# Experts' weights loaded as 112 and 15 rows, norms' scaling moved from GpSimd to VectorE, and new orders of work

## The edit

The experts' rows 0 to 126, one DMA of 127 rows before, come as two of 112 and 15 rows, and the copies of row 127 go to 128 partitions instead of 127; the same holds for the gate's weights (one DMA of 128 rows). The waits for the experts' loads count one DMA more. For the layernorms and RMS norms the scaling and the addition of epsilon (or the maximum with it) go from GpSimd to VectorE, GpSimd keeps the power -0.5. All four orders are new; among others `weS` comes earlier in GpSimd's list, and in `weH` ScalarE rounds the experts' weights earlier.

```diff
@@ TENSOR, its last lines
-    low 0 0 4   low 0 1 5   high 0 2 3   high 0 3 7   l2T 2 0 4   low 1 3 2   low 1 2 5   gate 2 0 4   low 1 1 2
-    gateT 2 0 4   low 1 0 6   high 1 3 3   high 1 1 5   high 1 2 7   high 1 0 6   l2T 3 0 2   low 2 2 4   gate 3 0 7
-    low 2 3 0   low 2 1 1   gateT 3 0 4   low 2 0 7   high 2 1 5   high 2 2 0   high 2 3 6   high 2 0 4   low 3 2 7
-    low 3 3 1   high 3 2 0   high 3 3 2   low 3 0 1   low 3 1 3   high 3 1 4   high 3 0 5
+    proj 3 0 01   low 0 1 2   denT 3 0 3   low 0 0 4   l2T 2 0 5   high 1 2 2   low 1 3 6   high 1 0 7   high 1 3 3
+    gate 2 0 0   low 1 2 1   high 1 1 0   low 1 1 6   gateT 2 0 4   low 1 0 5   high 2 3 1   high 2 2 2   l2T 3 0 3
+    low 2 2 6   low 2 3 5   gate 3 0 3   low 2 1 4   gateT 3 0 3   low 2 0 5   high 2 1 0   high 2 0 6   low 3 3 3
+    low 3 2 7   high 3 3 1   low 3 1 2   high 3 2 3   low 3 0 7   high 3 0 0   high 3 1 2
@@ GPSIMD, the lines with weS
-    rq 3 0   xbo 1 0   xbo 0 0   rstd1 6 0   rstd1 7 0   rstd1 4 0   rstd1 5 0   rq 2 0   e01 0 0   e23 0 0   rq 4 0
-    rq 5 0   weS 0 0   e01 1 0   e23 1 0   xbo 2 0   wgS 0 0   rstd2 0 0   rq 6 0   rq 7 0   e01 2 0   e23 2 0
+    ctx_rk 0 0   wgS 0 0   rq 3 0   rstd1 5 0   rq 2 0   rstd1 6 0   rstd1 4 0   e01 0 0   weS 0 0   e23 0 0   rstd1 7 0
+    xbo 2 0   rq 4 0   rq 5 0   e23 1 0   xbo 1 0   e01 1 0   rstd2 0 0   rq 6 0   rq 7 0   e23 2 0   weL 0 0   xbo 3 0
...
-        We_last = sb("We_last", [P - 1, E, C])
+        We_last = sb("We_last", [P, E, C])
...
-            sp.dma_start(Wg_sb[:], Wg[0:P - 1]).then_inc(Wg_in, 16)
-            sp.dma_start(Wg_last[:], Wg[P - 1:P].to_broadcast([P - 1, E])).then_inc(Wg_in, 16)
+            sp.dma_start(Wg_sb[:], Wg).then_inc(Wg_in, 16)
+            sp.dma_start(Wg_last[:], Wg[P - 1:P].to_broadcast([P, E])).then_inc(Wg_in, 16)
             sp.wait_ge(Wg_zeroed, 2)
             sp.dma_start(WgS[P - 1:P, 0:E], row(bg)).then_inc(bg_in, 16)
-            sp.dma_start(We_sb[0:P - 1], We[:, 0:P - 1].rearrange("e h o -> h e o")).then_inc(We_in, 16)
-            sp.dma_start(We_last[:], We[:, P - 1:P].rearrange("e h o -> h e o").to_broadcast([P - 1, E, C])).then_inc(We_in, 16)
+            for r in (slice(0, P - 16), slice(P - 16, P - 1)):
+                sp.dma_start(We_sb[r], We[:, r].rearrange("e h o -> h e o")).then_inc(We_in, 16)
+            sp.dma_start(We_last[:], We[:, P - 1:P].rearrange("e h o -> h e o").to_broadcast([P, E, C])).then_inc(We_in, 16)
             sp.dma_start(We_sb[P - 1:P], be.rearrange("(a e) o -> a e o", a=1)).then_inc(We_in, 16)
...
             def rstd1_(p, n):
...
-                step(pool.tensor_scalar(var1[:, b, a:e], mv1[:, b, a:e, 1], 1.0 + LN_EPS, LN_EPS * LN_EPS, ALU.mult, ALU.add))
                 pool.tensor_tensor(rstd1[:, b, a:e], var1[:, b, a:e], half[:, 0:e - a], ALU.pow).then_inc(rstd1_made, 1)
...
             def rq_(p, n):
...
-                step(pool.tensor_scalar(msq[:, b, a:e], ssq[:, b, a:e], 1.0 / D, RMS_EPS * RMS_EPS, ALU.mult, ALU.max))
                 pool.tensor_tensor(rqk[:, b, a:e], msq[:, b, a:e],
...
             def weS_(p, n):
 
-                pool.wait_ge(We_in, 48)
-                pool.tensor_tensor(We_sb[0:P - 1], We_sb[0:P - 1], We_last[:], ALU.subtract).then_inc(WeS_made, 1)
+                pool.wait_ge(We_in, 64)
+                pool.tensor_tensor(We_sb[0:P - 1], We_sb[0:P - 1], We_last[0:P - 1], ALU.subtract).then_inc(WeS_made, 1)
...
             def stats1_(p, n):
...
-                last.then_inc(mv1_made, 1)
+                dve.wait_ge(dve_step, step(last))
+                dve.tensor_scalar(var1[:, b, a:e], mv1[:, b, a:e, 1], 1.0 + LN_EPS, LN_EPS * LN_EPS, ALU.mult,
+                                  ALU.add).then_inc(mv1_made, 1)
...
             def ssq_(p, n):
...
-                dve.tensor_reduce(ssq[:, b, a:e], qksq[:, p % 2].rearrange("p t (g d) -> p t g d", d=D), AX.X,
-                                  ALU.add).then_inc(ssq_made, 1)
+                dve.wait_ge(dve_step, step(dve.tensor_reduce(ssq[:, b, a:e], qksq[:, p % 2].rearrange("p t (g d) -> p t g d", d=D),
+                                                             AX.X, ALU.add)))
+                dve.tensor_scalar(msq[:, b, a:e], ssq[:, b, a:e], 1.0 / D, RMS_EPS * RMS_EPS, ALU.mult,
+                                  ALU.max).then_inc(ssq_made, 1)
```

More of the change, by code:

```diff
@@ L27 @@
 TENSOR = """
[L28 to L37, removed]
@@ L38 @@
-    gateT 1 0 5   low 0 3 6   value 3 4 -   den 3 0 7   proj 3 0 01   denT 3 0 7   high 0 0 2   low 0 2 3   high 0 1 6
-    low 0 0 4   low 0 1 5   high 0 2 3   high 0 3 7   l2T 2 0 4   low 1 3 2   low 1 2 5   gate 2 0 4   low 1 1 2
-    gateT 2 0 4   low 1 0 6   high 1 3 3   high 1 1 5   high 1 2 7   high 1 0 6   l2T 3 0 2   low 2 2 4   gate 3 0 7
-    low 2 3 0   low 2 1 1   gateT 3 0 4   low 2 0 7   high 2 1 5   high 2 2 0   high 2 3 6   high 2 0 4   low 3 2 7
-    low 3 3 1   high 3 2 0   high 3 3 2   low 3 0 1   low 3 1 3   high 3 1 4   high 3 0 5
+    xT 0 0 0   weights 0 0 1   weights2 0 0 2   qkv 0 0 01   xT 1 0 3   ctxT 0 0 4   qkv 1 0 67   xT 3 0 2   ckv 0 0 45
@@ new lines @@
+    qkv 3 0 23   qkT 0 0 0   xT 2 0 1   qkT 1 0 1   qkv 2 0 67   maskT 0 0 4   ckT 0 0 5   score 0 0 01   score 0 1 45
+    score 0 2 23   qkT 3 0 0   value 0 0 1   score 0 3 45   value 0 1 -   qkT 2 0 2   score 0 4 67   value 0 2 -
+    xT 6 0 3   xT 4 0 4   value 0 3 -   score 1 3 23   xT 5 0 0   score 1 1 45   value 0 4 -   score 1 0 23
+    score 1 2 45   qkv 4 0 67   qkv 5 0 23   den 0 0 0   value 1 0 1   proj 0 0 45   value 1 1 -   denT 0 0 0
+    score 1 4 67   value 1 2 -   qkT 5 0 2   value 1 3 -   xT 7 0 3   value 1 4 -   qkT 4 0 0   qkv 6 0 23   qkv 7 0 45
@@ new lines @@
+    score 2 2 01   den 1 0 6   score 2 1 01   score 2 3 67   score 2 0 23   qkT 6 0 0   l2T 0 0 1   proj 1 0 45
+    qkT 7 0 6   value 2 0 7   score 2 4 23   value 2 1 -   denT 1 0 0   gate 0 0 1   value 2 2 -   score 3 4 23
+    value 2 3 -   score 3 0 01   score 3 1 23   gateT 0 0 6   score 3 2 45   high 0 3 0   value 2 4 -   low 0 3 1
+    l2T 1 0 4   high 0 2 5   den 2 0 6   proj 2 0 47   value 3 0 6   denT 2 0 2   gate 1 0 3   value 3 1 -   high 0 0 3
+    gateT 1 0 5   score 3 3 01   value 3 2 -   high 0 1 2   value 3 3 -   low 0 2 4   value 3 4 -   den 3 0 5
@@ L43 @@
+    proj 3 0 01   low 0 1 2   denT 3 0 3   low 0 0 4   l2T 2 0 5   high 1 2 2   low 1 3 6   high 1 0 7   high 1 3 3
+    gate 2 0 0   low 1 2 1   high 1 1 0   low 1 1 6   gateT 2 0 4   low 1 0 5   high 2 3 1   high 2 2 2   l2T 3 0 3
+    low 2 2 6   low 2 3 5   gate 3 0 3   low 2 1 4   gateT 3 0 3   low 2 0 5   high 2 1 0   high 2 0 6   low 3 3 3
+    low 3 2 7   high 3 3 1   low 3 1 2   high 3 2 3   low 3 0 7   high 3 0 0   high 3 1 2
 """
 SCALAR = """
-    weights 0 0   lnT 0 0   weights2 0 0   lnT 1 0   sq 0 0   ctxT 0 0   sq 1 0   lnT 3 0   v 0 0   v 1 0   csq 0 0
@@ L46 @@
[L46 to L50, removed]
@@ L51 @@
-    gexp 1 0   dens 3 0   scale 0 3   scale 0 2   scale 0 0   scale 0 1   l2H 2 0   scale 1 3   gs 2 0   scale 1 2
-    scale 1 0   gexp 2 0   scale 1 1   l2H 3 0   scale 2 2   gs 3 0   scale 2 3   gexp 3 0   scale 2 0   scale 2 1
-    scale 3 2   scale 3 3   scale 3 0   scale 3 1
+    lnT 0 0   weights 0 0   sq 0 0   lnT 1 0   v 0 0   weights2 0 0   ctxT 0 0   sq 1 0   lnT 3 0   cv 0 0   csq 0 0
+    v 1 0   lnT 2 0   sq 3 0   qkH 1 0   qkH 0 0   ckH 0 0   v 3 0   sq 2 0   v 2 0   exp 0 0   exp 0 1   exp 0 2
@@ new lines @@
+    qkH 3 0   exp 0 3   qkH 2 0   exp 0 4   lnT 6 0   lnT 4 0   exp 1 3   exp 1 1   lnT 5 0   exp 1 0   oT 0 0   sq 4 0
+    exp 1 2   sq 5 0   v 4 0   weH 0 0   dens 0 0   v 5 0   exp 1 4   qkH 5 0   lnT 7 0   oT 1 0   qkH 4 0   sq 6 0
+    sq 7 0   exp 2 2   v 6 0   dens 1 0   v 7 0   exp 2 1   exp 2 3   exp 2 0   l2H 0 0   qkH 6 0   qkH 7 0   exp 2 4
+    gs 0 0   exp 3 4   exp 3 0   exp 3 2   gexp 0 0   exp 3 1   l2H 1 0   oT 2 0   dens 2 0   scale 0 3   gs 1 0
+    exp 3 3   oT 3 0   gexp 1 0   scale 0 2   dens 3 0   scale 0 1   l2H 2 0   scale 0 0   scale 1 3   gs 2 0
@@ L54 @@
+    scale 1 2   scale 1 1   scale 1 0   gexp 2 0   l2H 3 0   scale 2 3   gs 3 0   scale 2 2   scale 2 1   gexp 3 0
+    scale 2 0   scale 3 3   scale 3 2   scale 3 1   scale 3 0
 """
 VECTOR = """
-    consts 0 0   stats1 0 0   stats1 1 0   ctx_stats 0 0   apply1 0 0   apply1 1 0   gain 0 0   mask 0 0   stats1 3 0
-    ctx_apply 0 0   stats1 2 0   apply1 3 0   ssq 0 0   shift 0 0   ssq 1 0   apply1 2 0   qkn 0 0   ctx_ss 0 0
-    qkn 1 0   ssq 3 0   qkL 0 0   ckn 0 0   cbias 0 0   qkL 1 0   qkn 3 0   ckL 0 0   stats1 6 0   stats1 7 0
@@ L59 @@
[L59 to L63, removed]
+    consts 0 0   stats1 0 0   stats1 1 0   apply1 0 0   ctx_stats 0 0   apply1 1 0   stats1 2 0   stats1 3 0
@@ new lines @@
+    ctx_apply 0 0   ssq 0 0   apply1 3 0   apply1 2 0   shift 0 0   ssq 1 0   qkn 0 0   stats1 5 0   ctx_ss 0 0
+    qkn 1 0   mask 0 0   gain 0 0   ssq 3 0   ckn 0 0   qkL 1 0   qkL 0 0   cbias 0 0   ckL 0 0   qkn 3 0   ssq 2 0
```

(32 more changed lines are left out.)

## The computation

```python
def layernorm(x, g, b): ...   # (x - mean) * rsqrt(var + 1e-5) * g + b
def rmsnorm(x, gamma): ...    # x / max(|x| / sqrt(64), 1e-8) * gamma

def xattn(ctx, latents, mask, ...):      # ctx (4, 77, 96), latents (4, 512, 128), 2 heads of 64
    xn, ln = layernorm(ctx), layernorm(latents)
    q = ln @ Wq.T
    k, v = split(concat([xn @ Wkv.T, ln @ Wlkv.T]))    # 77 + 512 keys
    attn = softmax(where(mask, rmsnorm(q) / 8 @ rmsnorm(k).T, -max))
    return (attn @ v) @ Wo.T + bo

def ffn(x, W, b, Wg, bg):                # 8 experts of 128x128, the best 2 for each token
    gates = softmax(x @ Wg + bg)
    top_k_gates, top_k_idx = top_k(gates, 2)
    all_out = einsum('bsh,eho->bseo', x, W) + b
    return sum(top_k_gates * take(all_out, top_k_idx))

x = x + xattn(ctx_768, norm(x), mask, ...)
x = x + ffn(norm(x), W, b, Wg, bg)       # norm: layernorm without gain and bias
```

## The kernel as it stood

| | before |
|---|---|
| median of 2 runs | 141.81 us |
| the profiled execution, its own time | 139.27 us |
| its span | 137.5 us |
| busy in the span: TensorE, VectorE, GpSimd, ScalarE | 104.9, 81.9, 81.8, 67.8 us |
| busy from 42 to 64 us: TensorE, VectorE, GpSimd, ScalarE | 12.86, 6.66, 0.89, 8.43 us |
| DMA share and rate from 42 to 64 us | 0.07, 22 GB/s |
| TensorE busy from 84 to 104 us | 20.00 us |
| TensorE busy from 104 to 120 and from 120 to 137.5 us | 13.60 and 11.95 us |

### Its profile

One profiled execution on the slowest core, in us unless ns is written; L12 is line 12 of the kernel. 1 busy time (PEld: TensorE's weight loads), 2 busy tenths in 40 slices (PEclk: granted clock), 3 DMA queues, 4 the chain that ended last, 5 costly groups with the idle time before them and its releaser, 6 DMA issues.

```text
span 137.5 us, 2250 instructions
## 1 busy us (share of the span) xinstructions
PE 104.9 (76%) x651; PEld 57.9 (42%) x651; DVE 81.9 (60%) x334; ACT 67.8 (49%) x153; POOL 81.8 (60%) x92
## 2 busy tenths in 40 slices
PE   0575996999999999000049999999999998499930
PEld 0242564733546335000024553454348866277720
DVE  0636589984453527000003446699696999999980
ACT  2241367877777466100004983465435876186640
POOL 1632869989973000004998593279920898629993
PEclk9999999999999999855556999999999999999998
DMA  4444000000000000000000000000000002011121
GB/s 132 84 120 149 13 22 24 22 22 27 24 22 22 22 27 22 22 22 11 0 0 0 0 5 0 0 0 2 5 0 0 0 7 76 0 41 37 39 76 38
DMA packets 6600, 3.90 MB, mean 28 GB/s; under 512 B 2252, under 2 KB 6204, under 8 KB 6589
## 3 DMA queue, kind: packets, MB, share of 16 engines
q1 hardware_dynamic: 5757, 3.40, 8.3%
q10 hardware_dynamic: 832, 0.36, 1.0%
HBM read 2.71 MB, written 1.05 MB: 27 GB/s over the span
## 4 chain that ended last, share of the span: by engine, by line
PE 39%; issue 21%; POOL 14%; DVE 13%; SPq 5%; ACT 3%; DMA 2%; POOLq 1%; ACTq 0%; DVEq 0%
PE PS L999 11%; PE PS L981 8%; PE PS L933 6%; PE PS L1018 4%; POOL pair L473 4%; DVE part L871 3%; POOL rqk L406 2%; DMA mask<-in_mask_BxS_bk_dram 2%; PE PS L1039 2%; DVE l L804 2%; POOL low L474 2%; POOL e L440 2%; POOL e L447 2%; SPq L340 2%; PE PS L944 2%
## 5 line engine op out<-in xcount | busy, mean ns | idle before, releaser
L636 ACT ACTIVATE scaled<-PS,w 128x128 f32<-128x128 f32 x64 | 17.9, 381 | 7.3 <-PE PS L1084 4.4
L804 DVE TENSOR_SCALAR l<-x,mv,rstd 128x127 f32<-128x127 f32 x16 | 8.5, 593 | 20.1 <-POOL rstd L460 20.1
L586 ACT ACTIVATE probs<-PS,shift 128x1024 f32<-128x1024 f32 x16 | 17.6, 1116 | 4.8 <-PE PS L981 4.2
L1018 PE MATMUL PS<-e,ones 128*32 128x256 f32 x64 | 5.1, 447 | 15.9 <-POOL e L447 15.9
L999 PE MATMUL PS<-probs,V_sb 128*64 128x512 f32 x64 | 17.3, 618 | 0.0
L473 POOL TENSOR_TENSOR pair<-scaled 128x512 f32<-128x512 f32 x8 | 10.4, 1296 | 10.2 <-ACT scaled L636 9.5
L933 PE MATMUL PS<-WT,lnT 128*128 128x384 f32 x32 | 15.2, 612 | 1.0 <-ACT lnT L515 0.9
L423 POOL TENSOR_TENSOR We_sb<-We_sb,We_last 127x1024 f32<-127x1024 f32 x1 | 2.3, 2339 | 21.1 <-DMA We_sb<-in_L_ffn_b_dram 21.1
L1082 PE MATMUL PS<-WeH,l2H 128*128 128x512 f32 x32 | 13.6, 425 | 0.1
L406 POOL TENSOR_TENSOR rqk<-msq,half 128x8 f32<-128x8 f32 x8 | 13.3, 1659 | 0.7
L1084 PE MATMUL PS<-WeH,l2L 128*128 128x512 f32 x32 | 12.7, 397 | 0.0
(11 more groups left out here) (131 smaller groups left out, 236.0 us busy)
## 6 DMA issues: line engine op xcount, KB each, us to landing
out_dram<-x SPq DMA_DIRECT2D x8, 128.0 KB, 1.7
x_sb<-in_x_dram SPq DMA_DIRECT2D x3, 256.0 KB, 3.5
We_sb<-in_L_ffn_W_dram SPq DMA_DIRECT2D x1, 508.0 KB
We_last<-in_L_ffn_W_dram SPq DMA_DIRECT2D x1, 508.0 KB
x_sb<-in_x_dram SPq DMA_DIRECT2D x2, 128.0 KB, 2.5
Wlkv_sb<-in_L_xattn_Wlkv_dram ACTq DMA_DIRECT2D x1, 128.0 KB, 2.9
ctx_sb<-in_ctx_dram SPq DMA_DIRECT2D x1, 115.5 KB
Wkv_sb<-in_L_xattn_Wkv_dram ACTq DMA_DIRECT2D x1, 96.0 KB, 2.8
```

The source lines that it names most:

```text
L586: act.activation(probs[p % 2][n][:], ps[:], ACT.Exp, bias=shift[:, 0:1], scale=1.0).then_inc(probs_made, 1)
L636: last = act.activation(scaled[k][:, n % 2, e], ps[:, e], ACT.Copy, scale=w[:, m, e:e + 1])
L1018: last = pe.matmul(bank("den", p, 0)[r, 0:c], ones[0:rows], src[0:rows, h, g * c:(g + 1) * c], start=(i == 0), stop=(i == len(sources) - 1))
```

## On the chip

New time over old: 0.9242, so faster.

| | before | after |
|---|---|---|
| median | 141.64 us (139.00 to 142.05, 10 runs) | 128.79 us (127.76 to 129.25, 11 runs) |
| ratio, 95% interval | | 0.9242 [0.9171, 0.9312] |
| the profiled execution, its time and its span | 139.27 and 137.5 us | 128.96 and 127.2 us |
| busy: TensorE, VectorE, GpSimd | 104.9, 81.9, 81.8 us | 104.1, 92.7, 77.1 us |
| TensorE idle in the span | 32.6 us | 23.1 us |

The change gains 7.6% by the ratio and 12.9 us by the medians. The ratio rests on the two undisturbed runs of before, at 139.0 and 139.1 us, while the other eight took 141.2 to 142.1 us, so it shows a smaller gain than the two medians do.

What follows compares the result with a forecast made beforehand. TensorE was taken to set the pace to about 104 us, with ScalarE, VectorE and GpSimd sharing the tail behind. The sum was 141.8 - 15.9 - 2.0 - 0.3 - 0.7 = 122.9 us, between 119 and 126.5.

Steps and rivals of the forecast that it cites:

- The main cause: Experts' 508 KB loads: 127 rows go through one DMA engine; 112 and 128 rows spread, landing before 25 us.
- strongest rival: Loads stay on one engine because of the broadcast or 512 byte pieces; time stays at 142 us; within 2% had chance 0.03.
- The sum for it: TensorE's gain from the new loads: 15.9 us of waiting and 2.0 us of halved clock taken off 141.8 us.
- the hole: TensorE before the denominators of batch 1: the 15.91 us wait for GpSimd's sum of exponentials goes.
- the halved clock behind it: TensorE after the wait: 24 matmuls 1.4 us and the QKV product 0.6 us faster, together 2.0 us.
- The norms' scaling: 21 small operations moved from GpSimd to VectorE shorten norm chain links by some 0.2 us, mostly hidden; 0.3 us counted.
- the new orders may recover about 1 us, or lose as much: Tail behind 104 us, TensorE busy 25.5 of 33.5 us: new orders gain or lose about 1 us; 0.7 subtracted.

Runs made afterwards that it cites:

- e01, e23: Not a run: a job in GpSimd's list, one of its three large additions of 2.4 us each in the kernel after.

## Review

### Why the prediction was right in its direction and wrong in its size

The prediction was 122.9 us, between 119 and 126.5; the kernel takes 128.79 us, so the time lies above the range. Three parts make up the 12.9 us: the new loads gained 19.4 us, the scaling on VectorE gained 0.8 us by the medians, which can't be told from noise, and the new orders lost 7.4 us, because three large additions on GpSimd now hold up VectorE's writes that TensorE waits for.

**The main cause, named rightly.** The kernel before lost 15.91 us in TensorE because GpSimd stood idle for 21.11 us until the experts' weights had come, behind two loads of 127 rows that held SyncE's queue for 22.62 and 23.85 us one after the other. The prediction said that loads in 112 and 128 rows would spread over the DMA engines. With the loads alone changed the kernel took 122.16 us instead of 141.53, and its loads of 1 MB were issued in 2.9 instead of 46.5 us. This is the whole gain of the change, and more than it. It also settles the prediction's strongest rival, that the broadcast or the pieces of 512 bytes and not the count of rows serialised the loads: the new loads have the broadcast and the pieces still. The Trainium skill has the rule on its page "DMA: Bandwidth & Descriptors", in the section on why a DMA increments its semaphore by 16: the number of engines is the largest, up to 16, that divides the counts of the slowest dimension of both sides of the DMA, and 127 partitions give one engine. This case's trace agrees: a DMA share of 0.07 is close to 1/16, at 22 GB/s, and with 128 and 112 rows up to 173 GB/s flowed.

**The sum for it, right.** The prediction took 15.9 us for the hole and 2.0 us for the halved clock behind it from the time before, which leaves 123.9 us. The loads alone came out at 122.16 us, 1.7 us below; where this rest comes from was not followed up.

**The norms' scaling, right within the noise.** It counted 0.3 us gain. With the loads and the scaling changed and the orders old the kernel took 121.38 us, against 122.16 us with the loads alone; the intervals of the two ratios overlap.

**The step that failed: "the new orders may recover about 1 us, or lose as much".** The sum has them at 0.7 us gained. They lose 7.4 us (128.79 against 121.38). The prediction looked for their effect behind 104 us, in the tail; of the experts' subtraction it asked only whether its data would be there in time. What VectorE does beside the moved additions has no term in it. In the new order GpSimd's three additions of 2.4 us, `e01 0`, `weS 0` and `e23 0`, run from 28.05 to 35.11 us, and there VectorE writes `xh`, the normed tokens that TensorE transposes, of three units. Six writes of 0.34 us took 7.79 us, TensorE waited 3.59 us for them, and then worked for some 6 us at 1.2 instead of 2.4 GHz (granted 0.52 from 35.33 to 41.40 us; before the clock fell TensorE had idled from 31.7 us), which cost 2.34 us more. With one job (`rstd1 7`) moved in front of the three additions, so that they came 5.5 us later, the writes took 1.62 us and the kernel 122.25 us: 6.5 of the 7.4 us. With `weS` made 1.91 us shorter in its place, by leaving out the subtraction for seven of the eight experts, the writes were 1.91 us shorter and the kernel took 125.65 us. The remaining 0.9 us of the orders is within the spread of the runs and was not followed up.

**The sign was in the trace of before.** There VectorE's four writes of `l` (the tokens of the second norm, 128x127, 0.34 us each) took 1.11 us twice and 3.15 us twice. In one of the long cases GpSimd's `weL` ran beside them (89.58 to 91.94 us) and one write took 2.39 us; in the other (113.26 us) GpSimd's smaller additions did, of 0.72 and 1.32 us, and three writes took 0.86, 0.88 and 1.31 us. The timeline of VectorE and GpSimd before:

```profile
73.32 1.11 DVE L804 TENSOR_SCALAR l<-x,mv,rstd 128x127 f32<-128x127 f32 x4 [18.69 <-POOL rstd L460]
89.64 3.15 DVE L804 TENSOR_SCALAR l<-x,mv,rstd 128x127 f32<-128x127 f32 x4 [1.42 <-POOL rstd L460]
```

```profile
89.58 2.36 POOL L428 TENSOR_TENSOR WeL<-We_sb,WeH 128x1024 fp32r<-128x1024 f32 x1
```

The same line with the same shape at two lengths is what a reader should stop at; the group's mean of 593 ns on the page, against a median of 341, hides it. The Trainium skill names the mechanism on its page "SBUF — State Buffer", section "Who interferes with whom": VectorE and GpSimd share a pair of SBUF ports as an exclusive lock, held for a whole instruction, and a tensor_scalar that runs in a mode with two ports needs that pair. This case agrees for the large additions: VectorE's write ends only when the addition does (at most 2412 ns for one, against 2.45 us for the longest addition). It does not agree for GpSimd's power, as the last section shows, and there the measurement decides. Nor does every operation of VectorE stand still: beside a large addition in the kernel before, `qkn` and `QL`, which read PSUM, kept their 0.69 and 0.48 us.

```profile
32.94 0.69 DVE L716 TENSOR_TENSOR qkn<-PS,rqk 128x512 f32<-128x512 f32 x1 [1.56 <-POOL rqk L406]
33.96 0.48 DVE L728 SCALAR_TENSOR_TENSOR QL<-PS,gain,QH 128x256 fp32r<-128x256 f32 x1 [0.33 <-ACT KH L542]
```

```profile
32.87 2.37 POOL L440 TENSOR_TENSOR e<-probs,probs 128x1024 f32<-128x1024 f32 x1
```

### What to carry to other kernels

Look at the count of rows of each DMA: here two loads of 127 rows crept at 22 GB/s, and as 112 and 15 rows and as 128 rows they ran at up to 173 GB/s. When an order of work moves a large GpSimd operation, lay it beside VectorE's list and keep SBUF to SBUF operations that TensorE waits for out of its way; compare the minimum and maximum of a line, not its mean. When a change has several parts, try the one with the large term alone: here it was worth 19.4 us and the whole only 12.9.

### What the runs showed that was not expected

GpSimd's power does not hold VectorE up as its additions do. In the kernel before, six writes of `xh` took 1.66 us beside two powers of 0.70 us:

```profile
28.66 1.66 DVE L700 TENSOR_SCALAR xh<-x_sb,mv,rstd 128x128 f32<-128x128 f32 x6
```

```profile
28.71 0.19 POOL L398 TENSOR_SCALAR var<-mv 128x2 f32<-128x2 f32 x1
28.98 0.70 POOL L399 TENSOR_TENSOR rstd<-var,half 128x2 f32<-128x2 f32 x1
29.77 0.19 POOL L398 TENSOR_SCALAR var<-mv 128x2 f32<-128x2 f32 x1
30.04 0.70 POOL L399 TENSOR_TENSOR rstd<-var,half 128x2 f32<-128x2 f32 x1
```

By a lock held for each whole instruction the six could not have ended at 30.32 us, while the second power ran from 30.04 to 30.74 us, and without a longer write while the first ran from 28.98 to 29.68 us; four of GpSimd's instructions began within them. Whether the power holds the ports for a short part of its time only, or not at all, was not tried.
